# The four turns of the next unit, one by one between the matmuls of a unit's first two batches

### What does this kernel compute?

```python
h = relu(layernorm(x))                 # x: 8 x 2048 x 128, over the last axis, eps 1e-5
# adj: 2048 x 2048; weight: 128 x 128 x 7; both Chebyshev chains use the same adj
X = [h, A h, A^2 h, A^3 h, A h, A^2 h, A^3 h]
out = x + sum_k X[k] @ weight[:, :, k]
```

### What does the change do?

The four turns of unit u + 1 are no longer issued ahead of the matmuls of unit u. One stands after the first and one after the second matmul of each of the unit's first two batches. The waits of a turn stand ahead of the first of the four, and the signal behind the last, as before.

```diff
+            def turn_batch(u, b):
+                if b == 0:
+                    pe.wait_ge(centred, u + 1)
+                    pe.wait_ge(ht_ready, u - 1)
+                done = nc.tensor.transpose(ps_turn[u % 2][:, b * P:(b + 1) * P],
+                                           x_in[u % XIN][:, b * C:(b + 1) * C], ident[:])
+                if b == HB - 1:
+                    done.then_inc(turned, 1)
+
             def project(u):
+
                 pe.wait_ge(ht_ready, u + 1)
...
                     hi, lo = ht_hi[u % 2][:, cols], ht_lo[u % 2][:, cols]
+                    turning = u + 1 < UNITS and b < 2
                     nc.tensor.matmul(bank, hi, v_lo, start=True, stop=False)
+                    if turning:
+                        turn_batch(u + 1, 2 * b)
                     nc.tensor.matmul(bank, hi, v_hi, start=False, stop=False)
+                    if turning:
+                        turn_batch(u + 1, 2 * b + 1)
                     nc.tensor.matmul(bank, lo, v_hi, start=False, stop=True).then_inc(projected, 1)
...
             for u in range(1, UNITS):
-                if u + 1 < UNITS:
-                    turn(u + 1)
                 project(u)
```

### What did one profiled run look like?

The page is one execution under the profiler, slowest core; times in us unless marked ns, Lnnn a source line. Parts: engine busy times, 40 slices in busy tenths (PEclk is TensorE's granted clock), DMA queues, the critical chain, the costliest instruction groups (busy, mean ns, idle before and its releaser), DMA issues.

```text
span 965.9 us, 13454 instructions
## 1 busy us (share of the span) xinstructions
PE 958.0 (99%) x4276; PEld 791.5 (82%) x4276; DVE 782.7 (81%) x1316; ACT 630.4 (65%) x1070; POOL 612.5 (63%) x415
## 2 busy tenths in 40 slices
PE   8999999999999999999999999999999999999998
PEld 6888888888788888888888888888888888888887
DVE  6889698868878887897779779887897678779875
ACT  6899886877777777656555565655556565655552
POOL 3335499988999989743566276666865473293340
PEclk9999999999999999999999999999999999999999
DMA  6999977856653876942343325556542324224433
GB/s 178 292 252 285 273 284 291 308 189 254 227 194 124 294 266 211 367 176 89 101 161 112 107 88 210 210 185 244 190 160 89 108 88 153 88 96 171 150 128 131
DMA packets 57879, 181.70 MB, mean 188 GB/s; under 512 B 5968, under 2 KB 5968, under 8 KB 55248
## 3 DMA queue, kind: packets, MB, share of 16 engines
q1 hardware_dynamic: 48592, 155.67, 47.5%
q10 hardware_dynamic: 9216, 25.17, 6.7%
HBM read 136.77 MB, written 44.04 MB: 187 GB/s over the span
## 4 chain that ended last, share of the span: by engine, by line
PE 74%; POOL 7%; issue 4%; DMA 2%; DVE 0%; ACT 0%; POOLq 0%; SPq 0%; ACTq 0%; DVEq 0%
PE ps_proj L813 25%; PE ps_proj L815 25%; PE ps_proj L814 25%; POOL a_raw L693 3%; POOL r_sum L719 3%; DMA a_raw<-panels 2%; POOL u_blocks L693 1%; DMA u_blocks<-panels 1%; DVE a_raw L993 0%; DVE a_lo L1003 0%; ACT a_hi L876 0%; POOLq L540 0%; SPq L618 0%; POOLq L539 0%; DVE u_blocks L1040 0%
## 5 line engine op out<-in xcount | busy, mean ns | idle before, releaser
L813 PE MATMUL ps_proj<-r_ring,a_hi 128*128 128x512 f32 x1248 | 485.7, 389 | 1.3 <-DVE a_lo L1003 1.2
L814 PE MATMUL ps_proj<-r_ring,a_hi 128*128 128x512 f32 x1248 | 485.5, 389 | 0.0
L815 PE MATMUL ps_proj<-r_ring,a_lo 128*128 128x512 f32 x1248 | 485.5, 389 | 0.0
L1040 DVE TENSOR_TENSOR u_blocks<-u_blocks,ps_proj 128x512 f32<-128x512 f32 x468 | 307.1, 683 | 112.7 <-PE ps_proj L815 112.3
L876 ACT ACTIVATE a_hi<-a_raw 128x1024 fp32r<-128x1024 f32 x139 | 147.5, 1061 | 264.4 <-PE ps_proj L815 263.8
L719 POOL TENSOR_TENSOR r_sum<-u_blocks 128x512 f32<-128x512 f32 x172 | 237.0, 1396 | 107.4 <-ACT r_ring L913 106.9
L813 PEld LDWEIGHTS ps_proj<-r_ring,a_hi 128*128 128x128 f32 x1248 | 234.2, 188 | 50.6 <-DVE a_lo L1003 1.6
L815 PEld LDWEIGHTS ps_proj<-r_ring,a_lo 128*128 128x128 f32 x1248 | 234.2, 188 | 48.7
L814 PEld LDWEIGHTS ps_proj<-r_ring,a_hi 128*128 128x128 f32 x1248 | 234.2, 188 | 48.6
L1018 DVE TENSOR_TENSOR r_ring<-ps_turn,r_ring 128x512 fp32r<-128x512 f32 x308 | 197.7, 682 | 4.4 <-ACT r_ring L913 4.4
L1003 DVE TENSOR_TENSOR a_lo<-a_raw,a_hi 128x1024 fp32r<-128x1024 f32 x105 | 141.3, 1345 | 21.7 <-ACT a_hi L876 21.6
(11 more groups left out here) (50 smaller groups left out, 586.0 us busy)
## 6 DMA issues: line engine op xcount, KB each, us to landing
a_raw<-panels SPq DMA_DIRECT2D x98, 512.0 KB, 3.7
a_raw<-a_sums SPq DMA_DIRECT2D x64, 512.0 KB, 3.2
y_spill<-a_raw SPq DMA_DIRECT2D x32, 512.0 KB, 4.4
u_blocks<-y_spill SPq DMA_DIRECT2D x16, 1024.0 KB, 6.6
u_blocks<-panels SPq DMA_DIRECT2D x30, 512.0 KB, 5.5
a_sums<-a_raw ACTq DMA_DIRECT2D x22, 512.0 KB, 4.3
a_raw<-x_units SPq DMA_DIRECT2D x32, 256.0 KB, 3.7
out<-u_blocks ACTq DMA_DIRECT2D x32, 256.0 KB, 2.3
```

The source lines that it names most:

```text
L813: nc.tensor.matmul(bank, hi, u_lo, start=j == 0 and not more, stop=False, skip_group_check=more)
L814: nc.tensor.matmul(bank, hi, u_hi, start=False, stop=False, skip_group_check=more)
L815: last = nc.tensor.matmul(bank, lo, u_hi, start=False, stop=j == QB - 1, skip_group_check=more)
L1040: last = nc.vector.tensor_tensor(to, to, ps_hop[e % QB], ALU.add if into[b] > 0 else ALU.subtract)
```

### How long did it take before?

| | before |
|---|---|
| time, median of 3 runs | 967.79 us |
| time of the profiled execution | 967.75 us |
| span of the profiled execution | 965.9 us |
| TensorE matmuls (PE) busy | 958.0 us (99%) |
| TensorE weight loads (PEld) busy | 791.5 us (82%) |
| VectorE (DVE) busy | 782.7 us (81%) |
| ScalarE (ACT) busy | 630.4 us (65%) |
| GpSimd (POOL) busy | 612.5 us (63%) |
| granted TensorE clock, mean | 0.998 |

### What was predicted before the run?

The prediction took the loop of turn, relu, low half and matmul as the projection's bound: 3.47 us a unit instead of 3.21, 0.26 in 30 units, 7.8 us, taken as 7.2; little won back in the hops; 975.0 us, range 968.5 to 981.0.

### Did it help?

The kernel needs nearly the same time, 0.29% more.

| | before | after |
|---|---|---|
| time, median of 20 runs each | 967.10 us (965.53 to 970.68) | 969.34 us (967.61 to 973.06) |
| ratio, with 95% interval | | 1.0029 (1.0020 to 1.0038) |
| span of the profiled execution | 965.9 us | 966.5 us |
| a unit of the projection, mean | 3.204 us | 3.287 us |

A forecast was written before the change was run, and what follows sets the result against it.

The forecast's parts named there:

- TensorE saves nothing on lone turns: Projection stage: a lone turn hides its own weight load but exposes the following matmul's; the group exposed as many, 0.107 us a turn.
- The fourth turn starts 1.48 us into the unit: Projection unit, counted from its first matmul: five matmuls of 0.232 us and three turns of 0.107 precede the fourth turn.
- The loop becomes the limit of a unit: Projection: turn, relu, low half and the next unit's first matmul would bound a unit, instead of TensorE's gapless 3.21 us.
- The loop takes 3.47 us: Projection: relu starts at 1.88, low half ready at 3.24, next unit's first matmul at 3.47 instead of 3.21 us.
- a small discount: Projection, 30 units: 7.8 us of loss taken as 7.2, as some signal and load times may overlap.
- The relu's 0.40: From fourth turn to relu: a turn's record of about 0.28 us, then ScalarE starting 0.12 after its end.
- The 0.67: Predicted time from the relu's start to VectorE's start on the low half, in us, read from the profile before.
- The 0.19: Weight load assumed between the low half's 0.04 us signal and the next unit's first matmul, in us.
- The strongest way to the other side: Projection counter-case: hand-overs 0.25 us shorter, a lone turn a quarter of 0.232; unit 3.02 us, kernel near 962; faster: 0.09.

### Why the forecast had the right cause and too large a size

The measured outcome is 969.34 us against 967.10, 0.29% slower (0.20 to 0.38%). The main cause: with the turns spread over the first two batches, the last of the four starts 1.47 us into the unit, and from there ScalarE's relu, VectorE's low half and TensorE's weight load need 1.82 us, so that the next unit's first matmul streams 3.29 us after this unit's, while TensorE's own work in a unit takes 3.20. The measured unit is 3.287 us after and 3.204 before; 30 units give 2.5 us. It is shown from four sides. Single turns placed sooner, the last 1.27 us into the unit, cost nothing that the times show (ratio 1.0000, 0.9987 to 1.0013; unit 3.214). Four turns in one group, but as late as in the change, cost nearly the same (1.0017, unit 3.275, which is 0.071 of the 0.083 us). The changed kernel with the low half awaited by the third matmul, the first to read it, instead of the first is back at the time of before (1.0001, unit 3.223). And turns one matmul later still make a unit 3.521 us and the kernel 976.51 us.

Point by point:

- *TensorE saves nothing on lone turns.* This held, and they cost it next to nothing either. Where nothing waited for the low half, units with lone turns took 3.214 and 3.223 us against 3.204: up to 0.02 a unit, 0.6 us in 30. Behind the fourth turn of a unit the next weight load follows 0.11 us later (33.15 to 33.26 in the changed kernel's timeline), the 0.107 that a turn takes in the group. The Trainium skill, page "TensorE: Matmul & The Clock Gate", section "LDWEIGHTS (loading the stationary operand)", gives P / 1.2 ns for P columns, 107 ns for 128; these distances of 0.107 and 0.11 us agree, though the records of the loads last longer, 0.14 and 0.19.
- *The fourth turn starts 1.48 us into the unit.* It was 1.47.
- *The loop becomes the limit of a unit.* This held: the first weight load of a unit waits for the low half in 31 units, 8.1 us in all, where before it waited in one.
- *The loop takes 3.47 us, 0.26 more than a unit; 7.2 us in all after a small discount.* This is the step that failed, by size alone. The hand-overs behind the fourth turn, that is relu, low half, weight load and the signals between them, were put at 1.99 us and took 1.82. From the turn to the relu it was 0.31 us, not 0.40; from the relu to VectorE 0.63, not 0.67; from VectorE's end to the streaming matmul 0.05 + 0.14, not 0.04 + 0.19. The three errors sum to 0.17 us, 5% of the loop, but the forecast was the loop less 3.21, and of 0.26 that left 0.08 (with the turn 0.01 sooner).
- *Why they were too long.* Each was read from another instruction than the one in question. The relu's 0.40 took the 0.12 us that ScalarE starts after the end of a 512-column matmul's record and set it behind a turn of 128 columns; the relu starts 0.04 after the end of a turn's record (0.31 after its start, with a record of 0.27). The 0.67 belonged to a relu of 0.63 us, while one that starts when its turn is done takes 0.60. The 0.19 was the length of the record of a weight load, but behind a load that waited the matmul streamed 0.11 to 0.14 us after the load's start. By the Trainium skill, the same page, section "Single matmul latency", a single bf16 matmul of N columns takes (398 + N) / 2.4 ns, so one of 128 columns is 0.16 us shorter than one of 512; an estimate from it would have put the relu at 0.51 - 0.16 = 0.35 us, closer than 0.40 but still above the measured 0.31, which decides (these turns are f32).
- *The trace of the kernel before had the right numbers.* In its first units, before TensorE had work ahead, the whole chain stands open. In its timeline from 6 to 14 us:

```profile
11.11 0.60 PE L752 MATMUL ps_turn<-ident,r_sum 128*128 128x128 f32 x4
...
11.74 0.60 ACT L836 ACTIVATE r_ring<-ps_turn 128x512 fp32r<-128x512 f32 x1 [3.96 <-PE ps_turn L752]
...
12.37 0.69 DVE L985 SCALAR_TENSOR_TENSOR r_ring<-ps_turn,r_ring 128x512 fp32r<-128x512 f32 x1 [1.99 <-ACT r_ring L836]
...
13.12 0.19 PEld L769 LDWEIGHTS ps_proj<-r_ring 128*128 128x128 f32 x1 [0.28 <-DVE r_ring L985]
...
13.23 0.19 PEld L770 LDWEIGHTS ps_proj<-r_ring 128*128 128x128 f32 x1
```

  The fourth turn starts at 11.11 + 3 x 0.107 = 11.43, the relu 0.31 later, VectorE 0.63 after that, the load at 13.12, and its matmul streams at 13.23: 1.80 us. With 1.48 ahead of it the unit would have come out at 3.28 and the kernel 2.3 us above the one before, inside the measured interval. The rows that the forecast used come from the steady units, where ScalarE was busy when the turns ended and the chain could not be seen.
- *The strongest way to the other side, hand-overs 0.25 us shorter and turns at a quarter of a matmul.* The first half came nearly true, 0.17 us shorter; the second did not, as a lone turn still exposes a weight load of 0.11 us. Its sum also left out its own loop: with both halves true, 5 x 0.232 + 3 x 0.058 + 1.74 = 3.07 us would have held a unit, and not 3.02.

What stays open: runs of one kernel lie far apart (965.23 to 971.11 for the kernel before). TensorE's waits in the hops, 0 to 3.4 us in the profiled executions, may be behind much of it: the two executions with 3.4 and 3.2 us of waits took 971.51 and 971.24 us, where the medians of their kernels are 967.98 and 967.99. That they are the cause is not shown, and what sets them was not tried.

### What carries over to other kernels?

When work is moved inside a pipelined loop, write the loop of hand-overs beside the bound of the busiest engine: as long as the loop was shorter, moving cost next to nothing here (3.214 us a unit against 3.204), and beyond that a delay was paid in full in every pass (0.23 us later, 0.234 us a unit). If the two differ by a few per cent, the size hangs on the hand-overs, so read each from the very instructions that hand over, at a place where the receiver was waiting (here the first units), and not from a busy stretch or the length of another shape's record. A wait can also be moved instead of the work: here it was enough to let the first two matmuls, which do not read the late operand, go ahead (967.99 us, ratio 1.0001).

### What did the runs show of the hardware?

Some waits of TensorE were followed by a fall of its clock and others were not. In the changed kernel 31 loads waited, most of them 0.22 to 0.24 us, and from 10 us on the granted clock stayed at 1.00 (2.4 GHz). In the profiled execution of the kernel with single turns placed sooner, TensorE waited 1.93 us in the hops, up to 392.98 us, and the clock then fell to 0.50 (1.2 of 2.4 GHz) for some microseconds. The busy time by stretch (columns: stretch, its us, then busy us and number of records of PE, PEld, DVE, ACT and POOL, the granted clock, the DMA share and GB/s; 0.82 is a mean of both levels):

```profile
390.00:392.00 2.00, 1.06 (x5) 0.56 (x3) 0.30 (x1) 2.00 (x3) 2.00 (x2) 1.00 0.47 98
392.00:394.00 2.00, 1.02 (x3) 0.87 (x4) 2.00 (x3) 1.75 (x4) 2.00 (x3) 0.82 1.04 428
394.00:396.00 2.00, 2.00 (x6) 1.51 (x6) 1.78 (x4) 1.56 (x3) 2.00 (x3) 0.50 1.02 428
396.00:398.00 2.00, 2.00 (x9) 1.60 (x8) 1.21 (x2) 1.58 (x3) 2.00 (x1) 0.82 1.11 383
398.00:400.00 2.00, 2.00 (x11) 1.65 (x10) 1.59 (x3) 0.00 (x0) 2.00 (x3) 1.00 0.80 317
```

In the 2 us at 0.50 six matmul records stand where the stretch at 1.00 has eleven. The kernel in which the low half is awaited later shows the same behind a wait of 1.96 us. Waits in the hops of 1.23 us in the kernel before, and of 1.50 us, up to 249.32, in the same execution of the kernel with single turns sooner, were not followed by a fall.

At the start the two kernels differ too. In the kernel before the clock was granted at 0.92, 0.50 and 0.73 (means of both levels) in the three stretches of 2 us from 6 to 12 us, after waits of 0.94 and 0.78 us among little work, and the first eight matmuls took 3.65 us; in the changed kernel, with waits of 0.22 and 0.78 us, it is given as 1.00 and they took 2.09. But the granted clock of the profile does not tell all of the first microseconds. It is given as 1.00 for the twenty turns of the identity with which TensorE begins, while the weight loads of these turns last 0.23 us and not the 0.14 of later ones of their shape: in the kernel before until about 4 us, in the changed kernel to the last of the twenty and into the first turns of the work, at 6.27. So the two starts differ in more than their waits, and which difference mattered was not tried.
